# Moving a tile's frequency-map matmuls into the next tile's first row transform, and reordering two DMA issues

### Which function is being tuned?

```python
def _L1_conv_ref(x, w1, b1, gn_gamma, gn_beta, w_dw, b_dw, w_pw, b_pw, w_fp, b_fp):
    gx = x.reshape(bg, cg, h, w)                       # 512 groups of 32 channels
    ...
    gated = gx * sigmoid(xh_g) * sigmoid(transpose(xw_g, (0, 1, 3, 2)))
    ...                                                # x1: gated, normalised; x2: depthwise 3x3, then pointwise
    freq_mag = jnp.abs(jnp.fft.rfft2(gx, norm='ortho'))
    fm = freq_mag.mean(axis=-1)
    fmap = _bilinear_resize(fm, h, w)
    freq_feat = fmap[:, None] * w_fp.sum(axis=1)[None, :, None, None] + b_fp[None, :, None, None]
    s1 = softmax(x1.mean(axis=(-2, -1)), axis=-1)
    s2 = softmax(x2.mean(axis=(-2, -1)), axis=-1)
    wts = jnp.einsum('bc,bchw->bhw', s1, x2) + jnp.einsum('bc,bchw->bhw', s2, x1)
    weights = wts[:, None] + freq_feat
    return (gx * sigmoid(weights)).reshape(b, c, h, w)
# each layer is called on _gn(x) and added to x
```

### Which lines change?

On TensorE turn_fill(i+1, 5) comes ahead of pointwise and frequency_turn instead of behind them, and frequency_map(i) leaves the end of period i for the next period, behind row_transform(i+1, 0) and ahead of up(i+2, 0). On ScalarE the copy frequencies(i) goes from behind the fifth fill's copies to behind the sixth's, and the copy frequency_map(i) goes into the next period, behind rows_done(i+1, 0) and ahead of gate_softmax. On SyncE map_out(i, 0), the store of the first half of the map, is issued ahead of load_x(i+2) instead of behind it. The last tile's frequency map is called once behind the last period. The amount of work is the same.

```diff
-                                + ["d0", "nyq", "d1", "d2", "d3"] + ["gsum", "fm", "fmap"])
+                                + ["d0", "nyq", "d1", "d2", "d3"] + ["gsum", "fm"])
+        scalar_map = steps("scalar_map", ["fmap"])
...
@@ SyncE, map_out
-                    sp.wait_ge(scalar_spectrum.sem, scalar_spectrum.at(i, "fmap"))
+                    sp.wait_ge(scalar_map.sem, scalar_map.at(i, "fmap"))
@@ SyncE, period
                 if load:
                     load_low(i + 2, u)
+                map_out(i, 0)
+                if load:
                     load_x(i + 2)
-                map_out(i, 0)
                 map_in(i, 0)
                 map_out(i, 1)
                 map_in(i, 1)
@@ ScalarE, turned
-                    if k == 4 and before is not None:
-                        frequencies(before)
                 ...
                 act.activation(TP[64:128, :, 33, :], edge[0:64, :], ACT.Copy).then_inc(scalar_turn.done("pad1"), 1)
                 if before is not None:
-                    frequency_map(before)
+                    frequencies(before)
@@ ScalarE, period
                     rows_done(i, k)
                     if k == 0:
+                        if back:
+                            frequency_map(i - 1)
                         gate_softmax(i)
...
                     frequencies(i)
-                    frequency_map(i)
@@ TensorE, period
                 for k in range(4):
                     row_transform(i, k)
+                    if k == 0 and back:
+                        frequency_map(i - 1)
                     if new:
                         up(i + 1, 1 - u, k)
...
                     turn_fill(i + 1, 1 - u, 4)
+                    turn_fill(i + 1, 1 - u, 5)
                     pointwise(i + 1)
                 frequency_turn(i)
-                if new:
-                    turn_fill(i + 1, 1 - u, 5)
-                frequency_map(i)
                 if new:
                     logits(i + 1)
```

More of the change, by code:

```diff
@@ L815, in frequency_map @@
                     act.wait_ge(map_stored, 16 * (2 * i))
-                act.activation(MAP[:, 1], bank[6][:, 256:384], ACT.Copy).then_inc(scalar_spectrum.done("fmap"), 1)
+                act.activation(MAP[:, 1], bank[6][:, 256:384], ACT.Copy).then_inc(scalar_map.done("fmap"), 1)
             def sigmoid(i, q):
@@ L867, in _ @@
             period(NT - 1, 1, new=False)
+            frequency_map(NT - 1)
             for q in range(4):
```

### Where does the old version spend its time?

The page is one execution under the profiler, slowest core; times in us unless marked ns, Lnnn a source line. Parts: engine busy times, 40 slices in busy tenths (PEclk is TensorE's granted clock), DMA queues, the critical chain, the costliest instruction groups (busy, mean ns, idle before and its releaser), DMA issues.

```text
span 6581.2 us, 141466 instructions
## 1 busy us (share of the span) xinstructions
PE 5850.6 (89%) x46582; PEld 4742.3 (72%) x46582; DVE 5393.3 (82%) x10321; ACT 5073.5 (77%) x7335; POOL 1270.8 (19%) x554
## 2 busy tenths in 40 slices
PE   1888887679999999999999999999999999999998
PEld 1666664267777777777777777777777777777776
DVE  3677774668888888888888888888888888888887
ACT  4788861168888888888888888888888888888887
POOL 7999970300000000000000000000000000000000
PEclk8888887989999999999999999999999999999998
DMA  7888851423333333333333333333333333333332
GB/s 286 297 300 298 298 209 42 163 93 124 125 122 120 121 120 121 125 126 122 122 120 120 120 120 120 120 120 122 125 126 121 120 121 120 120 123 125 125 122 101
DMA packets 529058, 945.37 MB, mean 144 GB/s; under 512 B 380944, under 2 KB 414832, under 8 KB 496240
## 3 DMA queue, kind: packets, MB, share of 16 engines
q1 hardware_dynamic: 495616, 936.28, 40.5%
q10 hardware_dynamic: 33280, 8.39, 0.5%
q0 software_dynamic: 112, 0.05, 0.0%
HBM read 622.70 MB, written 321.91 MB: 144 GB/s over the span
## 4 chain that ended last, share of the span: by engine, by line
issue 81%; POOL 13%; PE 2%; DVE 1%; DMA 1%; ACT 1%; POOLq 0%; SPq 0%; DVEq 0%; ACTq 0%
POOL arena L517 8%; POOL arena L553 2%; POOL arena L557 2%; POOL arena L521 1%; POOL arena L534 1%; DMA arena<-in_x 1%; PE pair L1504 0%; PE pair L1691 0%; PE pair L1494 0%; PE pair L1555 0%; PE pair L1665 0%; PE pair L1586 0%; PE pair L1682 0%; PE pair L1865 0%; ACT arena L587 0%
## 5 line engine op out<-in xcount | busy, mean ns | idle before, releaser
L1748 PE MATMUL pair<-turn,arena 128*128 128x164 f32 x8192 | 1230.7, 306 | 99.4 <-DVE arena L1235 63.7
L1748 PEld LDWEIGHTS pair<-turn,arena 128*128 128x128 f32 x8192 | 1149.8, 190 | 231.5 <-issue 172.6
L1789 PE MATMUL pair<-dft_row,arena 128*128 128x128 f32 x8192 | 1036.4, 280 | 0.9 <-ACT arena L752 0.6
L553 POOL TENSOR_TENSOR arena<-arena 128x1 f32<-128x1 f32 x128 | 123.3, 963 | 4442.5 <-DVE arena L1212 4442.5
L1789 PEld LDWEIGHTS pair<-dft_row,arena 128*128 128x128 f32 x8192 | 956.1, 192 | 23.2 <-ACT arena L772 17.1
L1819 PE MATMUL pair<-arena,dft_col 64*128 64x256 f32 (+1 forms) x8192 | 946.2, 381 | 0.0
L1195 DVE SCALAR_TENSOR_TENSOR arena<-arena,pair 128x1024 f32<-128x1024 f32 x512 | 622.2, 1215 | 271.2 <-PE pair L1721 259.6
L1819 PEld LDWEIGHTS pair<-arena,dft_col 64*128 64x128 f32 x8192 | 778.1, 189 | 80.8
L772 ACT ACTIVATE arena<-pair 128x1024 f32<-128x1024 f32 x512 | 519.8, 1015 | 221.2 <-PE pair L1789 221.2
L1299 DVE TENSOR_TENSOR arena<-arena 128x1024 f32<-128x1024 f32 x512 | 673.8, 1316 | 17.0 <-DVE arena L1293 0.2
L1385 DVE SCALAR_TENSOR_TENSOR arena<-arena 128x1024 f32<-128x1024 f32 x512 | 645.6, 1281 | 29.8 <-ACT arena L825 11.7
(11 more groups left out here) (234 smaller groups left out, 9997.0 us busy)
## 6 DMA issues: line engine op xcount, KB each, us to landing
arena<-in_x SPq DMA_DIRECT2D x256, 2048.0 KB, 7.7
out<-arena SPq DMA_DIRECT2D x512, 512.0 KB, 4.0
arena<-low SPq DMA_DIRECT2D x768, 68.0 KB, 2.6
low<-arena SPq DMA_DIRECT2D x96, 256.0 KB, 2.0
map_turn<-arena SPq DMA_DIRECT2D x256, 64.0 KB, 2.3
arena<-map_turn SPq DMA_DIRECT2D x1024, 16.0 KB
col_sums<-arena ACTq DMA_DIRECT2D x32, 256.0 KB, 4.0
arena<-col_sums SPq DMA_DIRECT2D x128, 64.0 KB, 3.8
```

Source lines behind the costliest of these rows:

```text
L1748: ins = mm(at_, X[u][:, (c0 + c) * P:(c0 + c + 1) * P], turn[:, :], start=True, stop=True)
L1789: ins = mm(bank[2 + 2 * (k % 2) + c // 4][:, (c % 4) * P:(c % 4 + 1) * P], data, dft_row[:, :], start=True, stop=True)
```

### How fast was the old version?

| what | value |
|---|---|
| time, median of 3 | 6587.49 us |
| time of the profiled execution | 6582.97 us |
| its span | 6581.2 us |
| TensorE matmul busy | 5850.6 us (89%) |
| VectorE busy | 5393.3 us (82%) |
| ScalarE busy | 5073.5 us (77%) |
| mean granted TensorE clock | 0.967 |

### What was expected?

The prediction took a loop through TensorE and VectorE to set the period: the map's 0.89 us, less logits' earlier start, lengthens it by 0.30 us, 38 us over 127 tiles, giving 6626 us, 8 times in 10 between 6590 and 6660.

### Did it help?

Run time went up by 0.84%.

| | before | after |
|---|---|---|
| median of the runs | 6587.03 us | 6640.64 us |
| span of the profiled execution | 6581.2 us | 6638.9 us |
| TensorE matmul busy | 5850.6 us (89%) | 5831.9 us (88%) |
| VectorE busy | 5393.3 us (82%) | 5394.8 us (81%) |
| mean granted TensorE clock | 0.967 | 0.967 |

The change makes the kernel slower: 53.6 us, a ratio of 1.0084 with a 95% interval of 1.0067 to 1.0102. Over the 127 places where one tile follows another this is 0.42 us a tile. Busy times differ by 0.3% at most and the clock is the same, so the time went into waits.

The account below looks back on a forecast made before the run.

Parts of the forecast that it names:

- The change removes two waits of TensorE: TensorE's tail of a tile: the waits ahead of frequency_turn, 0.39 us, and frequency_map, 0.32 us, go; no matmul is removed.
- Logits starts 0.05 us behind VectorE's product: TensorE's logits matmul: VectorE's product ends at 3312.93 regardless of TensorE, so logits starts at 3312.98 instead of 3313.57.
- The map adds 0.89 us to the way from logits to the first add_low: Logits to first add_low: 2.76 us plus the map's 0.89, so add_low comes 0.30 us later, 38 us over 127 tiles.
- The store ahead of the x load frees SyncE: SyncE: issuing the map store earlier about offsets the later second half of the map; counted at nothing.
- The rival, TensorE alone sets the pace and both waits vanish: TensorE's tail: VectorE has hidden slack, so 0.71 us x 127 = 90 us is saved, 6497 us; chance of faster 0.12.

### Why was the prediction right, and what it mis-sized?

The prediction was slower by 38 us, 6626 us with a range of 6590 to 6660; measured was 6640.6 us, 53.6 us slower. The main cause is the one it named. A period of this kernel is a loop through two engines: VectorE works nearly without a pause from its first add_low to the end of its frequency sums (busy 32.5 of 35.5 us; the 35.5 us are the same before and after), and from there TensorE has to get through logits, the row transform and the first up before VectorE can go on. The change put the frequency map's matmuls, 0.84 us, into that last stretch, and it could not start the stretch earlier to make up for them, because logits needs a VectorE product that stands behind the sums and two add_mean. VectorE's wait for the first up grew by 58.0 us in all. The time came out nearer to the forecast than its terms, as one of them was too large by 8 us and another, put at nothing, was 22 us.

- *The change removes two waits of TensorE, 0.39 and 0.32 us a tile.* Right: of their 94.5 us in all, 91.6 are gone. A wait ahead of logits, 1.1 us a tile and 137.8 us in all, took their place. Waits of the engine with the most busy time were thus no measure of what could be won.
- *Logits starts 0.05 us behind VectorE's product.* Right: in one tile it ends at 3373.46 us, and logits starts at 3373.52.
- *The map adds 0.89 us to the way from logits to the first add_low, which took 2.76 us.* This is the term that was mis-sized. In the periods within a pass of TensorE's loop the way is 3.59 us, a little under 2.76 + 0.89 = 3.65, as the map takes 0.84 there. In the periods behind the loop's jump it is 3.95 us: 0.36 us of the jump show. Before the change TensorE passed its last wait 0.9 us of matmul work earlier, ahead of the map, and the jump hid behind that work; behind the first two tiles all gaps from logits to the row transform were 0.22 us. What the gaps have beyond 0.22 us adds up to 22 us. From the end of VectorE's sums to the first add_low it was 5.07 us before and is 5.31 us in the periods without the jump. So 127 x 0.24 = 30 us for the longer way and 22 us for the jump give 52 us, beside 53.6 measured. The forecast had 38 us for the first and nothing for the second.
- *The store ahead of the x load frees SyncE, which offsets the later second half of the map; counted at nothing.* The price was right, its reason was not. SyncE's wait for the store's landing fell by 925 us, but new waits for the map's two halves took its place, and its main waits add up to 3331 us, not less than the 3217 us before. TensorE's wait for the map's rows stayed at 9.5 and 10.1 us in all, so neither the later half of the map nor the store's place shows.
- *The rival, TensorE alone sets the pace and both waits vanish, 6497 us.* It did not come about: with the map alone moved, and the fill, the turn and the store back in their places, the kernel took 6649.5 us, 1.0098 (1.0081 to 1.0114) of the kernel before, although only one of the two waits was gone in it. In a stretch at equal clock its period is 41.02 us, as with the whole change, against 40.60 us before. So the map's move carries all the cost, and with the map moved the reordering of the fill gives nothing, as logits waits for the same product either way. The 9 us that this kernel took beyond the whole change lie mostly in one period, 7 us longer, with TensorE at half clock for over 13 us.

Two more kernels show where the loop is tight. With VectorE's product for logits made ahead of the two add_mean, the wait ahead of logits fell from 1.1 to 0.2 us, the jump was hidden again, and in the stretch where the clock stayed at its upper level a period took 40.57 us, as before the change (40.60), and not 41.02; the whole took 6614.0 us, as TensorE dropped to 1.2 GHz for 3.4 us in 44 periods, each 0.85 us longer for it, an estimated 37 us. With the map's matmuls behind the first up instead of ahead of it the kernel took 6626.8 us: the first add_low came 0.84 us earlier in the loop and the rest of VectorE's chain 0.7 us later, because its second up was now late. Neither of these two places was free for 0.84 us of TensorE work, as VectorE takes up each up as it comes; a place behind the later ups was not tried, nor the fill's new order with the map left in its old place.

That the bared gap is the loop's jump was shown by a loop with four periods in a pass: the gap came in every fourth period only. Why the clock fell where it did in the kernel with the earlier product was not settled: ahead of a dip TensorE was busy 9.51 of 10 us, and in the same part of a period of the kernel before, without a dip, 9.57 of 10.

### What carries over to other kernels?

Before a wait is removed from the busiest engine, follow the work around the loop of both engines and ask which product the next item on that engine needs: here the removed 0.7 us came back as 1.1 us one matmul later. Work that is moved "into the next period" is moved ahead of whatever starts that period; look whether another engine is idle until that start, as VectorE was for 2.0 us. And look where the loop's jump lies: a wait right ahead of it bares it, while a wait that is followed by a microsecond of queued work ahead of the jump hides it.

### What did the runs show of the hardware that was not expected?

A jump of TensorE's loop shows as 0.36 us when the engine has nothing queued but the logits matmul, and as nothing when 0.9 us of matmuls stand ahead of it. The Trainium skill, "Advanced Engine Details and Errata", section Sequencer and Instruction Queues, says that other engine instructions can be read and queued while the sequencer is at a control instruction. The trace of the kernel before is in line with a queue that covers the jump, with 0.22 us at every tile; the 0.36 us bared after the change show that the cover lasts only as long as work is queued. The same page, section Control Flow Timing, gives about 108 ns for a compare-and-branch; the gap measured here is 0.36 us, and the measurement decides. What it is made of beside the branch no run shows.

With four periods in a pass of TensorE's loop the gap at the jump was 3.7 to 4.3 us, and code was loaded in every pass: the queue that carries instructions moved 424 packets, 6.95 MB, against 29 packets with two periods in a pass. That is 13 packets of 16.4 KB, 213 KB, for a pass of four periods, and so an estimated 107 KB for one of two, which was not loaded again. The Trainium skill, "Advanced Engine Details and Errata", section ISA Cache, has 128 KB on TensorE and 16 KB for 256 instructions. The trace agrees with both: the packets are of 16.4 KB, and 128 KB lies between the loop that stayed and the one that did not; no run here tried a length between the two.

After the pause at such a jump, in which TensorE was busy 0.86 us of 5, its granted clock was 0.50 for 6 us, which is 1.2 GHz, and the row transform took 3.78 instead of 2.03 us. Kernels with the same work differed in short dips as well: 3 of 3.4 us in the kernel before and 44 with the product for logits made earlier, at the same busy share to within a per cent. A comparison of periods has to be made in stretches of equal clock.
